# Second attention's eight context products placed between the turns of the expert weights

## What was changed

The eight context products, one behind the other after turn 23 before, now stand behind single turns: the first behind turn 4, then behind 9, 13, 15, 17, 19, and two behind turn 23. ScalarE copies them out in the same places. Their banks are 7, 7, 1, 0, 7, 1, 0, 4 in place of 2, 3, 4, 5 twice. The second count, of tiles 6 and 7, stands in bank 3 and no longer in bank 7. The turning of the first expert's rows, into bank 7, waits for the copy of the last context in that bank. No computation is added or left out. In the order of TensorE, contexts 0 and 1 come ahead of the transposes of the last two normalised tiles, and context 2 ahead of the second count.

```diff
-        KV1_BANK = [2, 3, 4, 5] * 2
+        KV1_BANK = [7, 7, 1, 0, 7, 1, 0, 4]
+        CONTEXTS_BEHIND = {4: (0,), 9: (1,), 13: (2,), 15: (3,), 17: (4,), 19: (5,), 23: (6, 7)}
...
-        COUNT_BANK = [0, 7]
+        COUNT_BANK = [0, 3]
...
                 take_weights(n // 3, n % 3)
-            for j in range(2 * B):
-                act.wait_ge(kv1_full, j + 1)
...
+                for j in CONTEXTS_BEHIND.get(n, ()):
+                    take_context(j)
             routed_experts()
...
+            def context(j):
+
+                before = [i for i in range(j) if KV1_BANK[i] == KV1_BANK[j]]
+                if before:
+                    pe.wait_ge(kv1_act, before[-1] + 1)
+                elif KV1_BANK[j] in W_LAST:
+                    pe.wait_ge(wt_in[0], W_LAST[KV1_BANK[j]] + 1)
+                dst = bank(KV1_BANK[j])
+                if j < B:
+                    ins = pe.matmul(dst, w1_k[:, :], c_t[:, j * SC:(j + 1) * SC], start=True, stop=True)
+                else:
+                    for c in range(CT):
+                        tok = (CT * (j - B) + c) * P
+                        ins = pe.matmul(dst[:, c * P:(c + 1) * P], c_t[:, tok:tok + P], w1_v[:, :],
+                                        start=True, stop=True)
+                ins.then_inc(kv1_full, 1)
...
                     transpose_weights(turned[0] // 3, turned[0] % 3)
+                    for j in CONTEXTS_BEHIND.get(turned[0], ()):
+                        context(j)
                     turned[0] += 1
...
+                pe.wait_ge(kv1_act, max(j for j in range(2 * B) if KV1_BANK[j] == 7) + 1)
                 transpose_rows(0)
...
-                            if e == 0:
-                                pe.wait_ge(kv1_act, 2 * B - 2)
...
-            for j in range(2 * B):
-                context(j)
```

More of the change, by code:

```diff
@@ L935, in take_weights, with take_context @@
                 act.activation(w_t[e][:, j, :], bank(W_BANK[k % N_W]), ACT.Copy).then_inc(wt_in[0], 1)
+            def take_context(j):
+                act.wait_ge(kv1_full, j + 1)
+                src = bank(KV1_BANK[j])
+                if j < B:
+                    act.activation(k1_t[:, j * BANK:(j + 1) * BANK], src, ACT.Copy).then_inc(kv1_act, 1)
+                else:
+                    dst = v1[:, CT * (j - B):CT * (j - B + 1), :]
+                    act.activation(dst, src.rearrange("p (t d) -> p t d", t=CT), ACT.Copy).then_inc(kv1_act, 1)
             def routed_experts():
```

## What the kernel has to compute

```python
def _L1_xattn_ref(query, key, value, Wq, bq, Wk, bk, Wv, bv):
    q = jnp.einsum('bld,de->ble', query, Wq) + bq
    k = jnp.einsum('bld,de->ble', key, Wk) + bk
    v = jnp.einsum('bld,de->ble', value, Wv) + bv
    scores = jnp.einsum('bqe,bke->bqk', q, k)
    attn = jax.nn.softmax(scores, axis=-1)
    out = jnp.einsum('bqk,bke->bqe', attn, v)
    return out
...
x = x + jnp.tanh(g_xattn[0]) * _L0_xattn_ref(_layernorm(x, axis=-1), ctx_512, ...)
x = x + jnp.tanh(g_ffn[0]) * _L0_ffn_ref(_layernorm(x, axis=-1), ...)      # top 2 of 8 experts, capacity 160
x = x + jnp.tanh(g_xattn[1]) * _L1_xattn_ref(_layernorm(x, axis=-1), ctx_512, ctx_512, ...)
x = x + jnp.tanh(g_ffn[1]) * _L1_ffn_ref(_layernorm(x, axis=-1), ...)
```

## The kernel as it stood

| | |
|---|---|
| median of 3 executions | 339.09 us (338.83 to 339.7) |
| the profiled execution's own time | 337.43 us |
| its span | 335.7 us |
| TensorE busy | 310.4 us, 92% of the span |
| VectorE, ScalarE, GpSimd busy | 224.0, 195.5, 115.8 us |
| chain that ended last: TensorE, GpSimd | 75%, 3% of the span |

### Profiler output for the unedited kernel

How to read it: one execution, slowest core, us unless ns; L and a number is a source line. 1 busy time by engine, 2 the same in 40 slices (tenths; PEclk the granted TensorE clock), 3 DMA queues, 4 the chain that set the end, 5 groups by cost and what they waited for, 6 DMA issues and landing times.

```text
span 335.7 us, 7496 instructions
## 1 busy us (share of the span) xinstructions
PE 310.4 (92%) x2885; PEld 190.9 (57%) x2885; DVE 224.0 (67%) x536; ACT 195.5 (58%) x417; POOL 115.8 (34%) x209
## 2 busy tenths in 40 slices
PE   4689979999999999999999999999997899999995
PEld 1344743444444444344478677777795367676665
DVE  5979898988988898866644052233331857779665
ACT  3358589889898998777468733333346255422221
POOL 5546823334642334304387103444442211110000
PEclk9999999999999999999999999999999999999999
DMA  7879783930409004160081373000002200000101
GB/s 170 180 175 213 144 209 81 214 85 2 162 11 302 13 2 142 53 191 4 10 235 49 87 199 82 18 13 27 22 11 84 60 0 2 1 2 0 31 3 31
DMA packets 35827, 27.83 MB, mean 83 GB/s; under 512 B 5627, under 2 KB 33070, under 8 KB 35792
## 3 DMA queue, kind: packets, MB, share of 16 engines
q1 hardware_dynamic: 33595, 25.26, 29.8%
q0 software_dynamic: 1280, 1.88, 1.8%
q10 hardware_dynamic: 917, 0.21, 0.3%
HBM read 11.89 MB, written 5.26 MB: 51 GB/s over the span
## 4 chain that ended last, share of the span: by engine, by line
PE 75%; ACT 7%; DVE 6%; issue 4%; DMA 3%; POOL 3%; SPq 1%; DVEq 0%; ACTq 0%; POOLq 0%
PE psum L1629 12%; PE psum L1823 11%; PE psum L1904 8%; PE psum L1571 5%; PE psum L1595 4%; PE psum L1892 4%; PE psum L1811 4%; PE psum L1647 2%; POOL rows_in L763 2%; PE psum L1598 2%; ACT parts L912 2%; PE psum L2007 2%; ACT qk_r L912 2%; PE psum L1999 1%; PE psum L1761 1%
## 5 line engine op out<-in xcount | busy, mean ns | idle before, releaser
L1174 DVE TENSOR_REDUCE nmax<-psum 128x2 f32<-128x1024 f32 (+2 forms) x88 | 103.1, 1214 | 12.0 <-PE psum L1571 7.4
L912 ACT ACTIVATE parts<-psum 128x512 f32<-128x512 f32 (+1 forms) x88 | 45.2, 568 | 8.4 <-PE psum L1595 8.0
L1823 PE MATMUL psum<-p_more,kcat 128*128 128x320 f32 (+2 forms) x160 | 40.2, 396 | 0.9 <-DVE p_more L1305 0.7
L785 POOL DMA_INDIRECT rows_back<-qcat,back_at x24 | 22.9, 952 | 46.2 <-ACT qcat L945 40.2
L1823 PEld LDWEIGHTS psum<-p_more,kcat 128*128 128x128 f32 x160 | 26.1, 190 | 9.1 <-issue 0.9
L1309 DVE TENSOR_TENSOR qcat<-psum,qk_r 128x320 f32<-128x320 f32 (+2 forms) x40 | 16.7, 422 | 21.1 <-ACT qk_r L953 21.0
L953 ACT ACTIVATE qk_r<-psum 128x320 f32<-128x320 f32 (+2 forms) x40 | 15.4, 384 | 24.0 <-PE psum L1823 22.7
L1629 PE MATMUL psum<-parts,v_aug 128*9 128x256 f32 (+1 forms) x352 | 28.2, 366 | 0.0
L1904 PE MATMUL psum<-h_t,kcat 128*128 128x512 f32 x60 | 28.1, 594 | 0.0
L1629 PE MATMUL psum<-qk_r,v_aug 128*9 128x256 f32 (+1 forms) x160 | 27.1, 370 | 0.0
L991 ACT ACTIVATE qk_r<-psum 128x512 f32<-128x512 f32 x15 | 9.0, 597 | 30.1 <-PE psum L1904 30.1
(11 more groups left out here) (244 smaller groups left out, 625.1 us busy)
## 6 DMA issues: line engine op xcount, KB each, us to landing
kcat<-parts SPq DMA_DIRECT2D x18, 192.0 KB, 4.0
qcat<-parts SPq DMA_DIRECT2D x24, 128.0 KB, 3.9
kcat<-ones_b SPq DMA_DIRECT2D x8, 192.0 KB, 3.4
kcat<-in_L_ffn_wi_gate_dram SPq DMA_DIRECT2D x6, 256.0 KB, 4.3
kcat<-in_L_ffn_wi_up_dram SPq DMA_DIRECT2D x6, 256.0 KB, 4.5
kcat<-in_L_ffn_wo_dram SPq DMA_DIRECT2D x6, 256.0 KB, 5.4
parts<-in_L_ffn_w_dram SPq DMA_DIRECT2D x3, 512.0 KB, 5.4
rows_in<-zeros SPq DMA_DIRECT2D x1, 1290.0 KB, 5.9
```

What stands on the lines that cost most here:

```text
L785: pool.indirect_dma_start(out=rows_back[:, :], out_offset=bass.IndirectOffsetOnAxis(ap=back_at[0:m, e, t:t + 1], axis=0), in_=eo[0:m, e % ...
L912: act.activation(p_slots[u % NPT][:, 0:w], s2_bank(s2_place[u])[:, 0:w], ACT.Exp, scale=SCALE).then_inc(p_in, 1)
L1174: dve.tensor_reduce(dst[:, :, n * g:n * (g + 1)], src.rearrange("p (r q k) -> p r q k", r=PAR, q=n), AX.X, ALU.max, negate=True).then_inc( ...
L1823: ins = pe.matmul(gate_up_bank(i, m)[:, 0:end - first], w_t[e][:, m, f * P:(f + 1) * P], xs_t[:, e % 2, first:end], start=True, stop=True)
```

## Timing with the edit

New time over old: 1.0052, so slower.

The changed kernel took 341.99 us in the median of 28 executions (337.5 to 343.46), against 339.31 us for the kernel before beside it (28 executions, 337.08 to 340.68). The ratio is 1.0052, 95% interval 1.0028 to 1.0076: slower, by some 1.8 us of 339. The ratio leaves out executions more than 1.5% above the fastest of their kernel, seven of the changed one, and the medians, which do not, stand 2.68 us apart. Both kernels scatter over 3 us and more. In the two profiled executions a good part of the difference comes from the opening, which the change does not touch: the first turn of expert weights starts at 168.12 us before and at 170.73 us after. All that follows is therefore read from the first turn on.

A forecast was written before the change was run, and what follows sets the result against it. TensorE and the road through count, slot numbers, scatters and loads were taken to end almost together, with TensorE bounding what follows. Scatters some 0.9 us later, 0.1 us taken off: 339.09 + 0.8 = 339.9 us, range 338.8 to 340.8 us.

The forecast's parts named there:

- TensorE's 7.05 us of context products hide behind the scatters: Before the first expert's rows: moving the eight context products from the end of TensorE's queue frees almost nothing.
- the contexts ahead of the count delay the scatters past their slack: Contexts 0 to 2: scatters start some 0.9 us later, rows land near 191.3 us, TensorE waits from near 190 us.
- the wait costs only its own length: Behind the first expert's rows: what follows is bound by TensorE and shifts by the same amount, 0.8 us in the sum.
- The slip of the count: Second count on TensorE: comes 1.74 - 0.29 + 0.87 - 0.42 = 1.90 us later.
- the first filled wait: TensorE ahead of turning the last normalised rows: contexts 0 and 1 fill a wait of 0.29 us.
- The slack of the scatters: GpSimd, between slot numbers done at 180.55 us and their scatter at 181.53 us: about 0.98 us.
- the wait's own price: TensorE waiting for the first expert's rows: 0.8 us added to the kernel's time.

## Afterwards

### Why the prediction was wrong

The main cause of the 1.8 us by which the changed kernel is slower is the fall of TensorE's clock behind a new wait. Three contexts stood ahead of the count, the first expert's rows landed late, TensorE idled 1.63 us for them, and the next twelve products ran mostly at 1.2 GHz: 5.12 us in place of 3.47 us. Filling that idle time with seven products that nobody reads took the twelve back to 3.47 us and the kernel from 1.0052 to 1.0004 times the time before, although the rows came just as late (22.77 us against 22.80 us behind the first turn of expert weights). The new wait itself moved the first gate and up product by 0.46 us, the smaller term.

- That TensorE's 7.05 us of context products hide behind the scatters, and that moving them frees nothing: right. With all contexts between turns but behind the count, the first product stood 23.67 us behind the first turn, against 23.70 us before.
- That the contexts ahead of the count delay the scatters past their slack, and that TensorE then waits for the rows: right, and the direction with it. GpSimd, which had been the later one, now waited 0.88 us for the slot numbers, and TensorE 1.63 us for the rows.
- That the wait costs only its own length, since what follows "is bound by TensorE and shifts by the same amount": this is the step that failed. What followed ran at another speed. The prediction itself had TensorE out of work near 190 us and the rows near 191.3 us, yet its sum had 0.8 us and held no term for the clock; 339.9 us was forecast with a top of 340.8, and 341.99 was measured. The clock term alone was 1.65 us in the changed kernel's trace. Holding back only the scatters of the old kernel, with contexts and banks untouched, made the same kind of wait (1.45 us) and the same fall, 6.49 us for the twelve.
- The slip of the count was mis-sized: 1.90 us forecast, 1.34 us measured (182.85 + 0.20 - 170.73 = 12.32 us from the first turn to its end, against 179.10 - 168.12 = 10.98 us). The idle time shown in a bracket understates what a filled wait gives back. Two transposes of rows took 0.60 us in the chain coming out of a wait and 0.23 us directly behind other products, so the first filled wait gave back 0.29 + 0.37 us and not 0.29 us. The count took 0.36 us in the chain out of its wait and 0.20 us behind other products, so the second gave back 0.42 + 0.16 us.
- The slack of the scatters, the time by which the slot numbers may slip before GpSimd waits for them, was mis-sized the other way: 0.98 us forecast, of which 0.27 us is the time from the last slot number to the start of a scatter and cannot be used, which leaves 0.71 us. The scatters came (184.73 - 170.73) - (181.53 - 168.12) = 0.59 us later, against 0.9 us forecast, and the first gate and up product 0.46 us later, against 0.8 us. Both errors together made the wait's own price too large, not too small.

The Trainium skill, in "TensorE: Matmul & The Clock Gate", section "What's actually happening", says that a monitor sets the array's clock by how busy it has been of late, and knows two levels, half and full. The trace agrees: the clock stood at 0.50 right behind the stretch where TensorE was busy 0.73 of 3 us, and at 1.00 when the same stretch was filled. The same section calls the number of slow products at a kernel's start "run-variable". In the middle of this kernel the price varied too: 1.65 us, 3.02 us and nothing behind waits of 1.63, 1.45 and 0.69 us.

One execution of the changed kernel showed a mean clock of 1.00 and took 337.5 us, 4.5 us under the median of the 28, more than a fall cost in the trace of the changed kernel. It had no fall, so not every execution pays. It was the only one of the 28 with a mean clock above 0.995; with the idle time filled there were five of twelve, and eleven of the 23 executions of the kernel before that ran beside them.

### What to carry to other kernels

Before filling an engine's small waits with work from elsewhere, ask what stands behind them in its queue: here the filler delayed a short product on which another engine's scatters hung, and moved a wait from two harmless places to one long one. A new wait of TensorE like those seen here, of 1.45 and 1.63 us, is to be costed twice, as its own length and as what follows at half the clock; where it cannot be removed, products that nobody reads can pay for themselves. Work that has slack is to stand behind everything that feeds the other chain: there it cost nothing, at the end of the queue or between the turns.

### What the runs showed of the hardware

That so short a wait brings the clock down was not expected: a single idle time of 1.45 to 1.63 us, with a second of 0.74 us close behind it, after some 20 us in which its other waits were of 0.43 us and less. In the kernel before only the 0.74 us stand there, and the clock stays at 1.00; with 0.69 us and 0.74 us it stayed in the one trace that is kept. The price of a fall ran from 1.65 us to 3.02 us, twelve products of 3.47 us taking 5.12 or 6.49 us, and is not in proportion to the wait. The 6.49 us are one execution's, the slowest of four.
